# Experts' weights loaded expert by expert from one tensor, with a semaphore each

## The diff under test

The weights are one tensor, expert behind expert with 16 KB a partition, instead of 16 overlapping tensors that differ in their start. An expert is loaded by two transfers of 1 MB (8 KB a partition) with a semaphore of its own, instead of 16 transfers for a group of four or two experts in pieces of 1 KB. Items 0 to 7 each wait for the expert of their number. On the sync queue experts 4 and 5 are issued ahead of the wait for the gathered rows of items 2 and 3, with the last store of `s_h2` between them. A product's address takes three register operations for most products, where it took one.

```diff
-    w_parts = [put(f"w_part{c}", [128, 7 * XW + 512], BF16, F1 + KB * c) for c in range(16)]
+    w_all = put("w_all", [128, NEXP * XW], BF16, F1)

-    ldwA, ldwB, ldwC = sems("ldwA", "ldwB", "ldwC")
+    ldw = [sem(f"ldw{x}") for x in range(NEXP)]

-    def load_experts(e, x0, n, done):
-        for c in range(16):
-            w, k = (s_w1, c) if c < 8 else (s_w2, c - 8)
-            a = w_parts[c]
-            dst = bass.AP(a.tensor, a.offset + x0 * XW, [[a.ap[0][0], 128], [XW, n], [1, 512]])
-            e.dma_start(dst, w[x0:x0 + n, :, ts(k, 512)].rearrange("x p n -> p x n")
-                        ).then_inc(done, 16)
+    def load_expert(e, x):
+        e.dma_start(w_all[:, x * XW:x * XW + XW // 2], s_w1[x]).then_inc(ldw[x], 16)
+        e.dma_start(w_all[:, x * XW + XW // 2:(x + 1) * XW], s_w2[x]).then_inc(ldw[x], 16)

     # sp_mlp, its end
         store_y(NT - 1)
+        load_expert(e, 4)
+        store_h2(NT - 1)
+        load_expert(e, 5)
         for i in (2, 3):
             e.wait_ge(ldhx[i], 16)
-        load_experts(e, 4, 2, ldwB)
-        store_h2(NT - 1)
-        load_experts(e, 6, 2, ldwC)
+        load_expert(e, 6)
+        load_expert(e, 7)

     # act_mlp, g == 3
                 for x in range(4):
                     e.wait_ge(ldf1s[x], 32)
                     e.wait_ge(ldf2s[x], 32)
-                load_experts(e, 0, 4, ldwA)
+                    load_expert(e, x)

     def pe_weights(c, v):
-        return w_parts[c][:, bass.ds(v * XW, 512)]
+        return w_all[:, c * 512:(NEXP - 1) * XW + (c + 1) * 512][:, bass.ds(v * XW, 512)]

     def pe_product(e, out, lhs, c, v, stop):
         w = pe_weights(c, v)
         mm = e.matmul(out, lhs, w, start=False, stop=stop)
-        e.free_register(e.lower_val(w.offset * 2 + F1 + KB * c))
+        e.free_register(e.lower_val(w.offset * 2 + F1))
+        if c > 0:
+            e.free_register(e.lower_val(w.offset * 2))
+            e.free_register(e.lower_val(w.offset))
         return mm

     # pe_first
-        if i in (0, 4, 6):
-            e.wait_ge({0: ldwA, 4: ldwB, 6: ldwC}[i], 16 * 16)
+        if i < NEXP:
+            e.wait_ge(ldw[i], 16 * 2)
```

More of the change, by code:

```diff
@@ L1602, in pe_weights, with pe_product @@
     def pe_weights(c, v):
-        return w_parts[c][:, bass.ds(v * XW, 512)]
+        return w_all[:, c * 512:(NEXP - 1) * XW + (c + 1) * 512][:, bass.ds(v * XW, 512)]
+    def pe_product(e, out, lhs, c, v, stop):
+        w = pe_weights(c, v)
+        mm = e.matmul(out, lhs, w, start=False, stop=stop)
+        e.free_register(e.lower_val(w.offset * 2 + F1))
+        if c > 0:
+            e.free_register(e.lower_val(w.offset * 2))
+            e.free_register(e.lower_val(w.offset))
+        return mm
     def pe_forget(e, v):
@@ L1611, in pe_forget @@
         e.free_register(v.val)
-    def pe_product(e, out, lhs, c, v, stop):
-        w = pe_weights(c, v)
-        mm = e.matmul(out, lhs, w, start=False, stop=stop)
-        e.free_register(e.lower_val(w.offset * 2 + F1 + KB * c))
-        return mm
     def pe_expert(e, q, s):
```

## What the kernel has to compute

```python
h = _layernorm(x) * (1 + ca) + sa
x = x + ga * _L0_attn_ref(h, ...)        # local attention, then an MLP 1024 -> 4096 -> 1024
h = _layernorm(x) * (1 + cb) + sb
# _L0_ffn_ref(h): 8 experts, the best 2 of each row
logits = cos_scores + route_scores
gates = _top_k_softmax(logits, TOP_K)
h1 = gelu(einsum('bsd,edh->bseh', h, w1) + b1)          # 1024 -> 512 per expert
expert_out = einsum('bseh,ehd->bsed', h1, w2) + b2      # 512 -> 1024 per expert
out = einsum('bse,bsed->bsd', gates, expert_out)
x = x + gb * out
```

## The kernel as it stood

| what | value |
|---|---|
| device time, 3 runs | median 1464.44 us (1443.7 to 1475.49) |
| profiled execution, its own time | 1433.42 us |
| its span on the slowest core | 1431.8 us (the eight cores: 1408.5 to 1431.8) |
| TensorE matmul busy | 1180.5 us, 82% of the span |
| VectorE, ScalarE, GpSimd busy | 672.3, 487.3, 290.4 us |
| DMA moved | 185.15 MB, mean 129 GB/s |

### Profiler output for the unedited kernel

One profiled execution on the slowest core, in us unless ns is written; L12 is line 12 of the kernel. 1 busy time (PEld: TensorE's weight loads), 2 busy tenths in 40 slices (PEclk: granted clock), 3 DMA queues, 4 the chain that ended last, 5 costly groups with the idle time before them and its releaser, 6 DMA issues.

```text
span 1431.8 us, 24473 instructions; the slowest of 8 cores (1408.5 to 1431.8 us)
## 1 busy us (share of the span) xinstructions
PE 1180.5 (82%) x7256; PEld 560.1 (39%) x7256; DVE 672.3 (47%) x1614; ACT 487.3 (34%) x789; POOL 290.4 (20%) x332
## 2 busy tenths in 40 slices
PE   1166989889899966899999989999898129899994
PEld 0022444444445444444444444444343014344441
DVE  0743777867865566303541642454276012334341
ACT  0213556575576565351142023014103013222220
POOL 0212111111101000200120212012314122544441
PEclk9678999999999976899999999999999569999997
DMA  9798346454322932697999898640485994688885
GB/s 171 123 194 177 93 104 153 108 117 117 89 60 56 187 84 104 107 180 169 187 150 93 155 178 109 106 124 8 124 263 133 164 118 74 123 160 142 146 148 74
DMA packets 90557, 185.15 MB, mean 129 GB/s; under 512 B 7963, under 2 KB 49090, under 8 KB 89348
## 3 DMA queue, kind: packets, MB, share of 16 engines
q0 software_dynamic: 51216, 90.82, 42.7%
q1 hardware_dynamic: 30772, 84.38, 22.1%
q10 hardware_dynamic: 8448, 8.39, 2.0%
HBM read 180.40 MB, written 76.27 MB: 179 GB/s over the span
## 4 chain that ended last, share of the span: by engine, by line
PE 61%; DMA 14%; DVE 8%; issue 7%; SPq 6%; ACT 2%; POOL 1%; DVEq 1%; POOLq 0%; ACTq 0%; another core or an unknown queue 0%
PE bank L1259 14%; PE bank L1284 13%; PE bank L1615 8%; PE bank L571 5%; SPq L1057 4%; PE bank L602 3%; DMA y<-yv,tok 3%; PE bank L576 3%; PE bank L653 3%; DMA s_h<-xh 3%; PE bank L671 2%; PE bank L638 2%; DVE nm L801 2%; DMA tri<-tri_in 1%; DMA xh<-x_in 1%
## 5 line engine op out<-in xcount | busy, mean ns | idle before, releaser
L1259 PE MATMUL bank<-zT,fc1w 128*128 128x512 bf16 x1024 | 230.0, 385 | 0.0
L1284 PE MATMUL bank<-fc2w,gT 128*128 128x512 bf16 x1024 | 228.2, 380 | 0.4 <-DMA fc2w<-wfc2T 0.4
L755 POOL TENSOR_SCALAR stat<-stat 128x1 f32<-128x1 f32 x66 | 25.3, 383 | 737.2 <-DVE stat L742 737.2
L958 ACT ACTIVATE Pb<-bank,nm 128x384 bf16<-128x384 f32 (+1 forms) x256 | 133.2, 573 | 105.4 <-DVE nm L801 100.1
L801 DVE TENSOR_REDUCE nm<-bank 128x1 f32<-128x384 f32 (+1 forms) x256 | 128.1, 542 | 46.2 <-PE bank L638 44.3
L1325 ACT ACTIVATE gT<-bank,smalls 128x512 bf16<-128x512 f32 x128 | 87.9, 687 | 168.5 <-PE bank L1259 167.8
L1259 PEld LDWEIGHTS bank<-zT,fc1w 128*128 128x128 bf16 x1024 | 99.3, 99 | 117.0 <-issue 6.2
L1284 PEld LDWEIGHTS bank<-fc2w,gT 128*128 128x128 bf16 x1024 | 97.4, 98 | 120.6 <-issue 9.3
L1754 DVE SCALAR_TENSOR_TENSOR yv<-bank,gat,rep_gb 128x512 f32<-128x512 f32 x92 | 64.8, 746 | 163.2 <-PE bank L1615 163.2
L1572 POOL DMA_INDIRECT y<-yv,tok x46 | 72.6, 1579 | 184.7 <-DMA y<-yv,tok 102.7
L1615 PE MATMUL bank<-w_part,gXT 128*128 x368 | 97.1, 387 | 0.0
(11 more groups left out here) (204 smaller groups left out, 1587.3 us busy)
## 6 DMA issues: line engine op xcount, KB each, us to landing
s_w<-w_in POOLq DMA_DIRECT2D x16, 1024.0 KB, 43.2
xh<-x_in SPq DMA_DIRECT2D x16, 512.0 KB, 8.2
mst<-wmod POOLq DMA_DIRECT2D x8, 1024.0 KB, 12.6
hre<-s_h SPq DMA_DIRECT2D x16, 512.0 KB, 7.0
s_x<-hre SPq DMA_DIRECT2D x16, 512.0 KB, 2.7
fc1w<-wfc1T POOLq DMA_DIRECT2D x8, 1024.0 KB, 18.5
fc2w<-wfc2T POOLq DMA_DIRECT2D x8, 1024.0 KB, 33.9
x1r<-s_x SPq DMA_DIRECT2D x16, 512.0 KB, 11.1
```

Of the source, the lines that this page charges most:

```text
L958: e.activation(Pb[s % 2][:, x, 0:w], bf(i % 3)[:, 0:w], AF.Exp, bias=nm[:, i % 8:i % 8 + 1], scale=-1.0).then_inc(exd, 1)
L1259: mm = e.matmul(bf(mu % 3), fc1w[:, m // 4, k, ts(m % 4, 128)], zT[:, k, :], start=(k == 0), stop=(k == 7))
L1284: mm = e.matmul(bf(4 + n), gT[:, m, ts(lt, 128)], fc2w[:, m, ts(n, 512)], start=False, stop=(m == 31))
```

## On the chip

The kernel now needs 2.7% more time.

The changed kernel takes 1485.15 us (median of 4 runs, from 1471.68) against 1463.62 us before (median of 4 now). The medians take in executions that were disturbed, one of them at 1590.79 us, while the ratio of 1.027 (95% interval 1.021 to 1.033) compares undisturbed ones alone. The changed kernel is slower. Its profiled execution took 1477.69 us.

A forecast was written before the change was run, and what follows sets the result against it. The prediction took the last stage to be bounded by waits for the experts' weights. Its terms, 50 + 5 - 5 - 5, gave 45 us, or about 65 in the better case; weighted to 62, 1402 us, range 1368 to 1434.

The forecast's parts named there:

- The step that failed: In each product of the experts' stage: three 32 ns sums plus a 98 ns weight load, 194 ns, hide under 229 ns.
- The prediction's own counter-case: Experts' stage: sums do not hide, each product about 64 ns longer, 47 us in all, kernel 1470 us; slower had chance 0.06.
- the two waits for weights: TensorE's waits ahead of items 4 and 6 in the experts' stage: some 50 of 57.8 us would go.
- 8 MB 40 to 50 us: Weight transfers of the last stage: 2 MB lands every 10 to 13 us, items 4 to 7 wait 5 to 10 us.
- The second mistake, in the adds: Adds of the first 13 items, a chain of 7.2 us each, hold back the later gathers: about 5 us lost.
- the gathers of items 2 and 3: Gathers of rows 2 and 3 queue beside 4 MB of weights in the experts' stage: about 5 us lost.
- the lower clock after each of the two waits: TensorE's cold clock after each wait for weights goes too: 2 or 3 us gained each time, 5 us in the sum.

## Looking back

### Why the prediction was wrong

The forecast was 1402 us, 62 us faster, with 0.85 for faster by over 2%; the kernel came out 2.7% slower. The main cause is the register sums with which TensorE's sequencer works out the address of each product's weights. With the sums taken out, by fixing each item's expert when the program is built, and the new transfers kept, the kernel took 0.993 of the time before instead of 1.027, about 50 us of a median of 1464; with the sums alone on the old transfers it took 1.026. An item takes 6.8 us with three sums a product and 5.39 us with none, one or two. The sums are not all of the miss: without them the new transfers gained only some 10 us and not 62, which the adds, the gathers and the clock below account for in part.

**The step that failed.** The prediction added three sums of 32 ns and a weight load of 98 ns to 194 ns, found this below the 229 ns of a product, and counted the sums as hidden. The trace after has a product every 305 ns, with 0.21 us of "issue" ahead of each weight load. The 32 ns is the length of a sum's record, not what a sum takes of the sequencer, and the start times of the records tell the two apart:

```profile
L1615 PEldq ALU_OP  x10: 32/32/36, 1199.5 to 1200.5; - x10
...
L1606 PEldq ALU_OP  x24: 32/36/36, 1393.0 to 1395.4; - x24
```

The first line is of the kernel before (core 7): ten sums in a row start 0.1 us apart, one for each product. The second is of the changed kernel: the 24 sums of eight products start 0.1 us apart too. Read from the single records, the median from one product to the next is 112 to 113 ns with one sum, 205 ns with two (the kernel before with one useless sum more per product, whose time stayed at a ratio of 1.000) and 305 to 306 ns with three, on every core. So a sum takes 92 to 100 ns and not 32, and the product's own two instructions 20 ns. Two sums stay below the 216 ns in which TensorE takes a product; three do not. The 112 ns stood in the trace before: with it three sums can take up to 336 ns (an estimate, three times 112), above the 229, and could not be counted as hidden.

The prediction's own counter-case, 64 ns more for each of 16 products, has the mechanism that came true; the runs show 89 ns more (305 for 216), and 16 of them are the 1.4 us by which an item grew. From item 18 on this is 39 us over 27 items (medians of the cores). Between items 10 and 18 next to nothing came on top of what the kernel without sums took (1 us), because the adds set the pace there. Another 7 us came ahead of item 10, where on each core 4 to 11 single sums have records of over 0.15 us, up to 1.13 us on the slowest core and 6.3 us on another, between 1091 and 1175 us; what held them is not known.

**How the sequencer shows in a profile.** No engine, semaphore or transfer is named; the idle time stands under "issue". Matmul busy time rises (1180.5 to 1224.6 us) though the matmuls are the same 7256: a product's record lasts 377 ns, so starts 305 ns apart leave no gap between products. And the loss vanishes for an item or two after a stall. Three sets of eight products of the changed kernel, the first right after a wait for weights, the second one item later, the third in the steady stretch (start us, us):

```profile
1158.29 3.59 PE L1606 MATMUL bank<-w_all,xT 128*128 x8
...
1166.28 1.90 PE L1606 MATMUL bank<-w_all,xT 128*128 x8
...
1393.26 2.58 PE L1606 MATMUL bank<-w_all,xT 128*128 x8
```

The wait itself gives the sequencer no lead: no sum is recorded between 1152.0 and 1157.8 us, so it stood still with TensorE. The lead comes right after. The granted clock is 0.50 there, the lower of the two levels (1.2 GHz), until 1163.8 us, and a product starts every 427 ns, which is longer than the 306 that the sequencer needs. So its sums get 7 products ahead by 1163.0 us. With the clock back, the next item's products run at 216 ns each; by 1171 us the lead is used up, and then each product waits for its sums. The Trainium skill, "TensorE: Matmul & The Clock Gate", section "Architectural detail: the array is 16× 32×32, not 1× 128×128", gives TensorE a queue of 64 entries; the largest lead in this trace is 8 products, that is 16 matmuls and weight loads, so no run here shows how deep the queue is.

**What was right.** The prediction had the two waits for weights nearly vanish (50 of 57.8 us): they fell to 4.2 us, and item 6 started 41 us earlier on core 7 (33 us as the median of the cores). The transfers were slower than thought, though: the prediction gave 8 MB 40 to 50 us, from the 30 us in which the first 8 MB had been issued, and they were under way from 1089.7 to 1157 us beside the adds and gathers, 68 us, where they had taken 83.

**The second mistake, in the adds.** Each add into the output waits for the one before it. The prediction gave 5 us to this chain, at 7.2 us an add. That pace was read after the weights had landed. The first four adds were far slower, and were so in the kernel before too, where TensorE's own stall hid it. The adds of items 0 to 5 on core 7 before (start us, us of issue):

```profile
1102.45 1.64 POOL L1572 DMA_INDIRECT y<-yv,tok  x1 [3.01 <-DVE yv L1754]
...
1120.75 1.61 POOL L1572 DMA_INDIRECT y<-yv,tok  x1 [12.88 <-DMA y<-yv,tok]
...
1136.84 1.59 POOL L1572 DMA_INDIRECT y<-yv,tok  x1 [13.20 <-DMA y<-yv,tok]
...
1153.50 1.62 POOL L1572 DMA_INDIRECT y<-yv,tok  x1 [11.33 <-DMA y<-yv,tok]
...
1176.28 1.61 POOL L1572 DMA_INDIRECT y<-yv,tok  x1 [17.41 <-DMA y<-yv,tok]
...
1192.36 1.61 POOL L1572 DMA_INDIRECT y<-yv,tok  x1 [11.71 <-DVE yv L1754]
```

From the first to the fifth they took 73.8 us, 18 us each; after the change the same four steps took 71.7 us on its slowest core (1119.02 to 1190.68). So faster weights did not make the adds faster, and the first add even started 13 us later (median of the cores 1112.4 for 1099.4 us; 4 us of this stand there already at item 0). The releaser of the last line before is VectorE, that is, TensorE's stall; after the change it is the previous add:

```profile
1190.68 1.61 POOL L1570 DMA_INDIRECT y<-yv,tok  x1 [13.65 <-DMA y<-yv,tok]
...
1198.45 1.61 POOL L1570 DMA_INDIRECT y<-yv,tok  x1 [3.56 <-DMA y<-yv,tok]
```

GpSimd issues the gathers of later items between the adds, so TensorE's lead of 41 us at item 6 was used up at item 18. That this chain holds a good part of the gain was tested on the kernel with the new transfers and no register sums: with the first four adds left out, item 18 and the end came 21.5 us earlier, counted from item 0, and the kernel was 0.9 to 1.4% faster. Issuing only the lists of the second part two adds earlier gained nothing: item 18 came 3.5 us later, counted from item 0, and waits for gathered rows stood in place of the wait for the lists.

**The gathers.** The prediction gave 5 us to the gathers of items 2 and 3 beside 4 MB of weights. Waits for gathered rows rose from 5.8 to 17.4 us. The gather of item 2 landed 15.46 us after its issue, where that of item 3, issued behind it, had taken 5.57 in the kernel before, and item 0's second products stand behind it in TensorE's order, which is why the first add came late:

```profile
1095.38 15.46 DMA hx<-s_h,tok
```

The Trainium skill, "DMA: Bandwidth & Descriptors", section "Queues, rings and completion order", says that an engine of the DMA takes turns between queues a whole packet at a time. A gather that has to share the DMA engines with the transfers of experts 4 and 5, issued from 1089.7 us, fits that, but no run shows the turns themselves; whether the length of the rows (8 KB for 1 KB) or only the earlier start of experts 4 and 5 made it slow was not tried.

**The clock.** The prediction counted 5 us for the lower clock after each of the two waits going with them. The lower clock did not go. TensorE was busy at a granted clock of 0.50 for 41.5 us between 1080 and 1300 us (median of the eight cores), where it had been 22.6 us. The kernel without sums has 41.6 us, and with the first four adds left out 25.1 us. The two long waits for weights had made room for several shorter ones, and the clock fell at these too: on core 6 at 1157.0 us in a wait of 4.2 us for weights, at 1177.5 after one of 2.0 us for rows, and at 1218.4 in one of 4.8 us for rows. In the kernel without sums, 19 us more at 427 ns a product instead of 216 are an estimated 9 us of the gain that did not come.

**What stays open.** It is not known why the first adds take 18 us: the one after the last weights had landed still took 19 us, beside the scatters of the lists. Nor is it known what made those single sums so long. The kernel with the sums alone, on the old transfers, has such sums too, on five of its eight cores, so the new transfers are not what it takes.

### What to carry to other kernels

An engine's sequencer is a resource like the engine: register sums of addresses are free up to a limit (here two a product of 216 ns) and then set the pace of every item, so price them from the time between the starts of their records, or by adding dummy ones, and not from the length of the records. When a long wait is removed, look for the serial chain that ran beside it, at the pace it has in that very stretch. A lead that TensorE wins early counts only if the queue that feeds it later (here GpSimd's, held by adds) moves forward too. And one long wait that turns into several short ones does not bring the clock back.

### What the runs showed of the hardware that was not expected

- A register sum whose record lasts 32 to 36 ns takes 92 to 100 ns of TensorE's sequencer, whether it needs the sum before it or not; the weight load and matmul of a product take it another 20 ns. So 34 sums an item cost nothing (ratio 1.000, 0.998 to 1.002), and 48 cost 1.4 us an item.
- After a wait, TensorE's sequencer gets ahead while the granted clock is 0.50 (427 ns a product), and not during the wait.
- Single sums are recorded with up to 1132 ns on the slowest core where the median is 36: 4 to 11 on each core of the changed kernel, one on one core of the kernel before and none on the other seven.
- Eight transfers of 1 MB were issued in under 1 us each, 32 of 256 KB in up to 8.8 us each; yet the same 8 MB took 68 us instead of 83.
- With at most two sums a product, items keep 5.393 to 5.396 us on every core and in every kernel over the last 20 items: a change of this pace shows a bound inside TensorE's own stream.
